# First attention of a four-stage network: logarithm-based roots and inverse sums, split value products, reordered outputs

**Profiler page.** How to read it: one execution, slowest core, us unless ns; L and a number is a source line. 1 busy time by engine, 2 the same in 40 slices (tenths; PEclk the granted TensorE clock), 3 DMA queues, 4 the chain that set the end, 5 groups by cost and what they waited for, 6 DMA issues and landing times. The chain is left out here.

```text
span 1099.5 us, 19359 instructions
## 1 busy us (share of the span) xinstructions
PE 833.6 (76%) x5743; PEld 675.2 (61%) x5743; DVE 861.6 (78%) x2897; ACT 579.6 (53%) x1260; POOL 110.0 (10%) x86
## 2 busy tenths in 40 slices
PE   5877942778887787777539899988577777589897
PEld 2666632667776776667316777778355555366775
DVE  5777747899999999996457888887398888577774
ACT  1233336998999999987113333333143333255653
POOL 1111000000000000000001112111053334000000
PEclk9788876787887778777759999999698889588988
DMA  1003000000000000000000000000000000000000
GB/s 44 25 19 124 41 8 3 4 6 3 2 2 4 3 2 2 2 1 1 1 0 1 1 0 0 0 0 1 0 1 0 0 0 2 1 1 0 0 0 40
DMA packets 20331, 9.52 MB, mean 9 GB/s; under 512 B 17728, under 2 KB 19776, under 8 KB 19904
## 3 DMA queue, kind: packets, MB, share of 16 engines
q1 hardware_dynamic: 20288, 8.99, 3.1%
HBM read 6.89 MB, written 1.05 MB: 7 GB/s over the span
## 5 line engine op out<-in xcount | busy, mean ns | idle before, releaser
L656 PE MATMUL psum<-QK,Qd 128*128 (+12 forms) x512 | 100.4, 353 | 44.9 <-DVE top L805 35.1
L668 PE MATMUL psum<-W,S 128*128 128x128 f32 x384 | 83.1, 388 | 61.0 <-DVE S L842 31.4
L656 PEld LDWEIGHTS psum<-QK,Qd 128*128 128x128 f32 x512 | 92.5, 230 | 57.3 <-DVE top L805 41.5
L668 PEld LDWEIGHTS psum<-W,S 128*128 128x128 f32 x384 | 66.3, 201 | 70.5 <-issue 32.1
L218 PE MATMUL psum<-fill_x,fill_w 128*128 128x512 bf16 x225 | 87.8, 467 | 17.7 <-PEq L177 8.9
L683 PE MATMUL psum<-PT,Vm 128*128 128x128 f32 (+1 forms) x512 | 91.4, 339 | 3.5 <-issue 3.5
L1131 POOL TENSOR_TENSOR Wn<-Wn,winv 128x1024 f32<-128x1024 f32 x16 | 32.0, 2000 | 603.8 <-DVE winv L1169 603.8
L805 DVE CUSTOM_DVE_ANT_0 S<-psum,causal 128x256 f32<-128x256 f32 (+15 forms) x256 | 61.7, 296 | 33.1 <-PE psum L656 25.8
L683 PEld LDWEIGHTS psum<-PT,Vm 128*128 128x128 f32 x512 | 79.4, 199 | 10.9 <-issue 4.4
L731 ACT ACTIVATE Ex<-Ex,scale 128x256 f32<-128x256 f32 (+15 forms) x256 | 78.3, 395 | 10.9 <-DVE Ex L821 10.7
L814 DVE TENSOR_TENSOR_SCAN Ex<-tables_sb,Ex 128x2176 f32<-128x2176 f32 x16 | 74.8, 4675 | 6.9 <-ACT Ex L721 6.9
(11 more groups left out here) (303 smaller groups left out, 1922.5 us busy)
## 6 DMA issues: line engine op xcount, KB each, us to landing
tables_sb<-tables SPq DMA_DIRECT2D x1, 2176.0 KB, 8.2
chunks<-x_chunks SPq DMA_DIRECT2D x16, 128.5 KB, 2.1
Qd<-QK SPq DMA_DIRECT2D x128, 8.0 KB
W<-weights SPq DMA_DIRECT2D x1, 1842.0 KB, 12.2
out<-h_all SPq DMA_DIRECT2D x1, 1024.0 KB, 3.8
W<-weights SPq DMA_DIRECT2D x1, 655.5 KB, 4.0
```

The source lines that it names most:

```text
L656: last = t_.matmul(psum[:, (u * NB + n) % 2, at:at + SPAN[j]], Qd[:, u, j].rearrange("p h q -> p (h q)"), QK[:, bass.ds(b * ROWS, SPAN[j]) ...
L668: last = t_.transpose(psum[:, 2 + 2 * ((3 * u + c) % 2) + n // 4, (n % 4) * P:(n % 4 + 1) * P], S2[:, at:at + P], ident)
```

**Timings so far.**

| what | before |
|---|---|
| median of 3 runs | 1101.8 us (1101.76 to 1103.83) |
| the profiled execution, and its span | 1101.46 us, 1099.5 us |
| granted TensorE clock, mean | 0.831 |
| busy over the span: TensorE matmul / VectorE / ScalarE / GpSimd | 833.6 / 861.6 / 579.6 / 110.0 us |
| 350 to 395 us: TensorE / VectorE / ScalarE busy, of 45 us | 36.11 / 42.33 / 41.70 us |
| 350 to 395 us: granted clock | 0.77 |
| the running sums (VectorE scan), 16 of them | first at 159.6, last at 487.3 us |
| first instruction of the next stage (L188) | 533.96 us |
| packets of the DMA engines | 20331, 9.52 MB |

**Reference program.**

```python
scores = einsum('bhqd,bhkd->bhqk', q, k) / sqrt(dk)          # 8 heads, dk = 8
p_ = softmax(where(mask, scores, -1e+32), axis=-1) * mask
distcum = cumsum(p_, axis=-1); disttotal = p_.sum(-1, keepdims=True)
dist = sqrt(clip((disttotal - distcum) * pos, 0.0))          # pos = |query - key|
gamma = -softplus(gammas)
total_effect = clip(exp(dist * gamma), 1e-05, 100000.0)
p = softmax(where(mask, scores * total_effect, -1e+32), axis=-1)
p = p.at[:, :, 0, :].set(0.0)
out = einsum('bhqk,bhkd->bhqd', p, v)                        # then @ out_w.T + out_b
```

**Modification.** The roots become a logarithm and an exponential of half of it, and the reciprocal of the row sums becomes a logarithm and a negative exponential, both on ScalarE; one table set with logarithm and exponential is loaded ahead of the stage. VectorE's multiply by the distance gets a floor, and the distance table itself is floored once, on GpSimd. The values go into their buffer by DMA and no longer by ScalarE. TensorE's order in a step changes: value products of heads 0 to 3, score groups 2 to 4, value products of heads 4 to 7, transposes, projection, score groups 0 and 1 of batch b+2, last transposes. On VectorE the outputs of b-2 come behind the running sums of b+1. Memsets of the setup move from VectorE to GpSimd.

```diff
             @block.gpsimd
             def _(pool):
-                nc.gpsimd.memset(S2[:, 0:P * HALF], -NEG)
-                nc.gpsimd.memset(S2[:, P * HALF:], 0.0)
+                g = nc.gpsimd
+                g.memset(Vm[:], 0.0).then_inc(w_gpsimd, 1)
+                g.memset(S2[:, 0:P * HALF], -NEG)
+                g.memset(S2[:, P * HALF:], 0.0)
+                g.memset(causal[:], 0.0)
+                g.memset(Qd[:], 0.0)
+                pool.wait_ge(w_gpsimd, 1)
+                for u in range(2):
+                    for kb in range(2):
...
+                        g.memset(ones, 1.0)
...
-                v.memset(causal[:], 0.0)
-                v.memset(Qd[:], 0.0)
-                st.link(v.memset(Vm[:], 0.0))
-                for u in range(2):
-                    for kb in range(2):
...
-                        last = v.memset(ones, 1.0)
-                st.step(last)
                 dve.wait_ge(loaded, 16)
...
                     pipeline(pool, step, AHEAD, BEHIND)
+                    pool.wait_ge(tables_landed, 16)
+                    g.tensor_scalar(tables[:, 0], tables[:, 0], 1e-10, None, ALU.max)
...
                  @block.sync
...
+                    def values(b, u):
+                        sp.wait_ge(pv_ready.sem, pv_ready.done(b, before=2))
+                        for kb in range(2):
+                            at = kb * H * P
+                            mine = Vm[:, u, at:at + H * (P + DK)].rearrange("p (h s) -> p h s", h=H)[:, :, 0:DK]
+                            sp.dma_start(mine, V[:, bass.ds(b * TT + kb, 1), :]
+                                         .rearrange("p t (h d) -> p (t h) d", h=H)).then_inc(v_landed[u], 16)
+
+                    for u in range(2):
+                        queries(u, u)
+                    with sp.Fori(1, B // 2) as i:
                         for u in range(2):
-                            b = 2 * i + u
-                            sp.wait_ge(s_ready.sem, s_ready.done(b, before=2))
...
+                            queries(2 * i + u, u)
+                            values(2 * i + u - 2, u)
+                    for u in range(2):
+                        values(B - 2 + u, u)
...
                 @block.tensor
...
                     def step(b, u, there):
-                        if there(1):
-                            scores(b + 1, 1 - u, range(0, 2))
                         if there(-2):
-                            weighted_values(b - 2, u)
+                            weighted_values(b - 2, u, range(0, H // 2))
                         if there(1):
                             scores(b + 1, 1 - u, range(2, NB))
+                        if there(-2):
+                            weighted_values(b - 2, u, range(H // 2, H))
                         if there(-1):
                             transposes(b - 1, 1 - u, (0, 1))
                         if there(-2):
                             projection(b - 2, u)
+                        if there(2):
+                            scores(b + 2, u, range(0, 2))
                         if there(-1):
                             transposes(b - 1, 1 - u, (2,))
...
                 @block.scalar
...
-                            last = a.activation(at, at, ACT.Sqrt, scale=scale[:, u, k:k + 1])
-                        last.then_inc(root_ready.sem, 1)
+                            last = a.activation(at, at, ACT.Ln, scale=scale[:, u, k:k + 1])
+                        last.then_inc(log_ready.sem, 1)
 
                     def effects(b, u):
+                        act.wait_ge(log_ready.sem, log_ready.done(b))
+                        a.activation(Y[:, u], Y[:, u], ACT.Exp, scale=0.5).then_inc(root_ready.sem, 1)
                         act.wait_ge(root_ready.sem, root_ready.done(b))
                         for part in PARTS:
                             a.activation(Y[:, u, part], Y[:, u, part], ACT.Exp, scale=-1.0).then_inc(te_ready.sem, 1)
+
+                    def inverse_sums(b, u):
+                        act.wait_ge(pv_ready.sem, pv_ready.done(b))
+                        act.wait_ge(o_ready.sem, o_ready.done(b, before=2))
+                        a.activation(inv[:, u], psum[D:2 * D, 6 + u, 0:ROWS], ACT.Ln).then_inc(log_steps, 1)
+                        act.wait_ge(log_steps, b + 1)
+                        a.activation(inv[:, u], inv[:, u], ACT.Exp, scale=-1.0).then_inc(inv_ready.sem, 1)
...
-                    def values(b, u):
-                        act.wait_ge(pv_ready.sem, pv_ready.done(b, before=2))
...
-                            last = a.activation(mine, V[:, bass.ds(b * TT + kb, 1), :]
-                                                .rearrange("p t (h d) -> p (t h) d", h=H), ACT.Copy)
-                        last.then_inc(v_ready.sem, 1)
...
                         if there(1):
                             exponentials(b + 1, 1 - u)
+                        if there(-2):
+                            inverse_sums(b - 2, u)
                         if there(-1):
                             shifted_exponentials(b - 1, 1 - u)
                         if there(0):
                             effects(b, u)
                         if there(-1):
-                            values(b - 1, 1 - u)
                             probabilities(b - 1, 1 - u)
                     act.wait_ge(prepared, 3)
+                    a.preload_act_table_set("natural_log_exp_and_others")
...
                 @block.vector
...
-                        v.tensor_tensor(Y[:, u], Y[:, u], distance, ALU.mult).then_inc(y_ready1.sem, 1)
                         st.end()
+
+                    def distances(b, u):
+                        v.scalar_tensor_tensor(Y[:, u], Y[:, u], 1e-20, distance, ALU.max, ALU.mult).then_inc(y_ready1.sem, 1)
...
                     def heads_outputs(b, u):
-                        dve.wait_ge(pv_ready.sem, pv_ready.done(b))
+                        dve.wait_ge(inv_ready.sem, inv_ready.done(b))
                         dve.wait_ge(y_done.sem, y_done.done(b, before=2))
-                        st.link(v.reciprocal(inv[:, u], psum[D:2 * D, 6 + u, 0:ROWS]))
                         v.tensor_tensor(oT[0:D, u, 1:], psum[0:D, 6 + u, 1:ROWS], inv[:, u, 1:], ALU.mult).then_inc(o_ready.sem, 1)
...
                         if there(-1):
                             shifted_scores(b - 1, 1 - u)
+                        if there(1):
+                            running_sums(b + 1, 1 - u)
                         if there(-2):
                             heads_outputs(b - 2, u)
                         if there(1):
-                            later_sums(b + 1, 1 - u)
+                            distances(b + 1, 1 - u)
                         if there(-2):
                             added(b - 2, u)
```

More of the change, by code:

```diff
@@ L26 @@
 STEPS_TO_FILL = 2
-STEPS_TO_ABS = 19
+STEPS_TO_ABS = 17
 NEG = -1e30
@@ L239, in build @@
         tables_landed = sem("tables_landed")
-        w_vector, w_scalar, w_tensor = sem("w_vector"), sem("w_scalar"), sem("w_tensor")
+        w_vector, w_scalar, w_tensor, w_gpsimd = sem("w_vector"), sem("w_scalar"), sem("w_tensor"), sem("w_gpsimd")
         with nc.Block() as block:
@@ L247, in _ @@
             def _(pool):
-                nc.gpsimd.memset(S2[:, 0:P * HALF], -NEG)
-                nc.gpsimd.memset(S2[:, P * HALF:], 0.0)
+                g = nc.gpsimd
[8 more added lines that the diff above has]
+                        at = kb * H * P
+                        ones = Vm[:, u, at + D:at + D + H * (P + DK)].rearrange("p (h s) -> p h s", h=H)[:, :, 0:DK]
+                        g.memset(ones, 1.0)
             @block.vector
@@ L257, in _ @@
                 assert st.n == STEPS_TO_FILL
-                v.memset(causal[:], 0.0)
-                v.memset(Qd[:], 0.0)
-                st.link(v.memset(Vm[:], 0.0))
-                for u in range(2):
-                    for kb in range(2):
-                        at = kb * H * P
-                        ones = Vm[:, u, at + D:at + D + H * (P + DK)].rearrange("p (h s) -> p h s", h=H)[:, :, 0:DK]
-                        last = v.memset(ones, 1.0)
-                st.step(last)
                 dve.wait_ge(loaded, 16)
@@ L618, in build @@
             q_landed = [sem(f"q_landed{u}") for u in range(2)]
+            v_landed = [sem(f"v_landed{u}") for u in range(2)]
             NB = len(BANKS)
@@ L622, in build @@
             prepared = sem("prepared")
-            v_ready, y_ready1 = Signal("vm_ready"), Signal("dist_ready")
+            y_ready1 = Signal("dist_ready")
             s_ready, top_ready = Signal("s_ready", NB), Signal("top_ready", NB)
-            e_ready, root_ready, te_ready, y_used = Signal("e_ready"), Signal("root_ready"), Signal("te_ready", 2), Signal("effects_used")
+            e_ready, log_ready, root_ready, te_ready, y_used = Signal("e_ready"), Signal("log_ready"), Signal("root_ready"), Signal("te_ready", 2), Signal("effects_used")
```

(51 more changed lines are left out.)

**Effect.** Change in run time: +0.71%.

The changed kernel takes 1110.66 us (median of 6 runs, 1109.14 to 1113.43) against 1103.91 us (6 runs, 1101.76 to 1105.57) for the kernel before on the same chip: a ratio of 1.0071, 95% interval 1.0056 to 1.0086 (the two medians alone give 1.0061). It is 6.8 us slower.

What follows compares the result with a forecast made beforehand. The prediction took ScalarE and VectorE as both nearly full around the change. From 1101.8 us, body plus 4, setup minus 3.5, filling minus 4 and drain plus 7.5 gave about 1106, stated as 1105 us, range 1096 to 1112.

Steps and rivals of the forecast that it cites:

- the drain: Last steps of the attention: shifted exponentials wait twice for the value products and the inverse sums, plus 7.5 us in all.
- Setup: Start of the kernel: with VectorE's memsets moved to GpSimd, the setup ends about 3.5 us earlier.
- Filling the pipeline: Start of the attention: table loads standing in series are dropped and scores are ready earlier, minus 4 us.
- Body: Thirteen batches of the attention: ScalarE gains nothing, late transposes add 0.3 to 0.5 us a batch, plus 4 us.
- The wait for the last transposes: In each body batch, the last copy of probabilities awaits transposes now behind two score groups, plus 0.3 to 0.5 us.

**Why the prediction was right in sign and range, and where it missed.**

The prediction was 1105 us, 1096 to 1112, slower with a chance of 0.48; measured were 1110.66 against 1103.91 us. The sign and the range hold, and the largest term, the drain, was seen for the right reason. One term of the sum was missing, and another came out half as large as forecast.

- Main cause. The kernel is slower because two things cost more than all the rest gives back. First, in the drain of the attention the inverse sums stand in ScalarE's program order ahead of the shifted exponentials and wait 2.31 and 7.82 us for value products, and the exponentials wait with them; the drain grew from 46.66 to 55.65 us. With the inverse sums moved behind the shifted exponentials, and nothing else, the drain took 48.33 us and the kernel 1099.1 us, 0.44% faster than the kernel before (1104.35 us beside it). Second, GpSimd's 5.70 us floor of the distance table, its maximum with a small constant, blocks VectorE at the end of the first stage; with the floor on VectorE the kernel took 1106.62 us, 4.0 less. Each was taken away by itself, not both together.
- Drain, forecast as plus 7.5 us because the shifted exponentials would wait twice for the products and the inverse: 9.0 measured. The mechanism was right.
- The step that failed: the prediction did not price the floor on GpSimd at all and held the first stage unchanged. A product of 128x2 elements on VectorE lasted 5.30 us instead of 0.16 while the floor ran, and the first stage took 128.38 us instead of 124.45; in four further kernels with the floor on GpSimd it took 131.22 to 131.57, as TensorE's granted clock was low in the batches behind it as well. With the floor on VectorE it took 124.84. The Trainium skill, page "SBUF — State Buffer", section "SBUF: two separate sides", says that VectorE and GpSimd share a port pair under an exclusive lock, which a VectorE instruction with two SBUF inputs contends for only against a GpSimd instruction that reads SBUF, and one in a two-port mode against any; the trace agrees: the 0.16 us product, with two inputs, stood still beside the floor, which reads.
- Setup, forecast as minus 3.5 us: minus 1.66 measured, from 16.11 to 14.45. The prediction counted on GpSimd's memsets ending later, but had VectorE run beside them undisturbed; in fact a 0.20 us instruction of VectorE took 1.75 us and three of together 0.56 us took 2.99 us, each until a memset ended. By that rule of the same section, the trace agrees here too: single-input instructions of VectorE waited for memsets, the small products with two inputs between them did not.
- Filling the pipeline, forecast as minus 4 us: the attention reached its fourth running sum after 77.05 us instead of 82.23, minus 5.2.
- Body, forecast as plus 4 us in thirteen batches: 22.04 to 22.23 us a batch, plus 2.3 in twelve. Two sizes were off, and they pull against each other. On ScalarE the prediction put what is added at 3.2 us a batch, as much as is removed, though its own terms, 2.10 and 0.95, make 3.05; the trace shows 2.8 us (0.74 for the inverse sums, 2.03 for the exponential with the gap behind it), so ScalarE gained about half a microsecond. The wait for the last transposes, put at 0.3 to 0.5 us a batch, grew by 0.8 (23.2 us over the body instead of 13.8). Its place was right: with the two score groups behind the last transposes, on top of the moved inverse sums, the last copy of probabilities waited 1.14 us, the period was 21.63 and the time 1096.26 us.
- That the time still lay inside the range is in part luck. The first stage (3.9 us), the setup (1.8) and the drain (1.5) came out worse than forecast, the filling (1.2) and the body (1.7) better. Forecast were 3.2 us more than the kernel before, measured 6.8.
- What the prediction had not seen in the body: where a removal and an addition stand in an engine's order counts more than their sum. The kernel before with log roots alone, 2.57 us of table loads less and 2.0 us of exponential more on ScalarE, took 1129.7 us, with a period of 23.81 us. As its trace reads, the exponential stands ahead of the probabilities, and TensorE's queue behind those (3.84 us of scores, 5.45 us of products) then holds up the masking by 2.5 us, where it was 0.6; part of this can be TensorE's granted clock, 0.72 over the body instead of 0.79. Splitting the products alone did not help (1130.02 us): the masking then waited 0.62 us, but VectorE's reciprocal waited for the second half, 13.0 us in the body. So the remaining parts of the full change buy back what its log roots cost; which of them buys how much is open.

**What to carry to other kernels.**

When work moves to another engine, write down what it waits for and what stands behind it in that engine's program order, for the steady state and for the last steps apart: a wait that long work hides in the body is bare in the drain. A large instruction on GpSimd that "runs beside" VectorE may stall VectorE for its whole length (5.30 of 5.70 us here, though the small products with two inputs beside the memsets were not held), and is to be priced so until a trace shows otherwise, above all where VectorE sits between short dependent steps; the work can go to VectorE itself, into a gap in which it waits anyway (1.29 us here). Removed time counts only if it stood on the loop that sets the period; as the trace with log roots alone reads, 2.6 us of table loads did not, and 2.0 us of exponential did.

**What the runs showed of the hardware.**

- GpSimd takes 5.70 us for the maximum of a 128x2176 table with a constant, VectorE 1.29 us. A VectorE product that lasted 0.16 us alone lasted 5.30 us beside it, and one of 0.20 us lasted 1.75 us beside a memset of GpSimd. The profile counts such a stall as busy time of the VectorE instruction, so no list of waits shows it.
- A switch of ScalarE's table set cost 1.28 us of load and about 0.03 us of gap: in the kernel before, the load began at 362.24 us, where the last copy, of 1.02 us from 361.19, had just ended. The Trainium skill, page "ScalarE: Activation LUTs", section "What ACT_TABLE_LOAD costs", gives about 1283 ns for the load and about 1380 ns of drain, 2.66 us in all; the load agrees, the drain does not show in this trace, and the measurement decides.
- The sixteen activations over 2176 columns took 4.88 us as a logarithm and 4.89 us as a square root: one function costs what the other does.
- Without table loads, with the inverse sums and the two score groups both moved back, one batch took ScalarE 21.4 us, and nothing but the last transposes held it up (1.14 us). VectorE, with its reciprocal gone, was busy 227.0 of the 259.6 us of that body, where it had been busy 249.0 of 264.6 in the kernel before.
